# Eight-core two-layer gated cross-attention and expert block: the order of all five engines' steps redrawn, recomputed scores split into two steps, six pairs of products on zeros placed first

**Profile.** The page is one execution under the profiler, slowest core; times in us unless marked ns, Lnnn a source line. Parts: engine busy times, 40 slices in busy tenths (PEclk is TensorE's granted clock), DMA queues, the critical chain, the costliest instruction groups (busy, mean ns, idle before and its releaser), DMA issues.

```text
span 134.1 us, 3550 instructions; the slowest of 8 cores (131.6 to 134.1 us)
## 1 busy us (share of the span) xinstructions
PE 116.5 (87%) x1244; PEld 95.9 (72%) x1244; DVE 105.2 (78%) x316; ACT 56.3 (42%) x152; POOL 43.5 (32%) x82
## 2 busy tenths in 40 slices
PE   0698999938499999999999999985898999999961
PEld 0686989937277988786778777764686988787740
DVE  0056779999789898599998979699896979986661
ACT  3002045706400743230152785270818389639800
POOL 0046395990625210500202441594523000102220
PEclk9999999999959999999999999999999999999999
DMA  4999999999300000000000000000000000000022
GB/s 124 193 265 300 324 306 335 345 356 352 132 0 2 0 5 0 5 0 0 5 0 5 0 0 5 5 0 2 0 0 0 5 0 10 0 5 5 5 73 78
DMA packets 3185, 10.89 MB, mean 81 GB/s; under 512 B 352, under 2 KB 1120, under 8 KB 2912
## 3 DMA queue, kind: packets, MB, share of 16 engines
q1 hardware_dynamic: 3168, 10.67, 25.8%
HBM read 10.14 MB, written 0.52 MB: 80 GB/s over the span
## 4 chain that ended last, share of the span: by engine, by line
PE 54%; DVE 20%; POOL 9%; issue 9%; DMA 5%; DVEq 1%; SPq 1%; POOLq 0%
PE bank L881 36%; PE bank L914 6%; DMA held<-data 5%; PE bank L924 3%; PE bank L937 3%; DVE e_smx L742 3%; PE bank L886 3%; DVE a_qt L651 2%; POOL d_xn L368 2%; POOL c_xb L322 2%; DVE a_xn L636 1%; DVE b_wt L713 1%; DVE c_smx L742 1%; DVE d_wx L873 1%; POOL e_xb L322 1%
## 5 line engine op out<-in xcount | busy, mean ns | idle before, releaser
L439 ACT ACTIVATE held<-bank 128x512 f32<-128x512 f32 x32 | 16.7, 607 | 11.7 <-PE bank L927 11.7
L881 PE MATMUL bank<-held 128*128 128x128 f32 (+1 forms) x80 | 15.3, 347 | 4.5 <-DMA held<-data 4.3
L881 PEld LDWEIGHTS bank<-held 128*128 128x128 f32 x80 | 13.2, 236 | 5.4 <-DMA held<-data 5.0
L735 DVE SCALAR_TENSOR_TENSOR held<-bank,b_wt,held 128x256 f32<-128x256 f32 x32 | 15.4, 481 | 1.2
L881 PE MATMUL bank<-we_h,b_th 128*128 128x512 f32 x32 | 11.4, 437 | 2.5 <-issue 2.5
L742 DVE TENSOR_REDUCE c_smx<-bank 128x4 f32<-128x512 f32 x16 | 10.1, 678 | 1.9 <-PE bank L914 1.9
L742 DVE TENSOR_REDUCE e_smx<-bank 128x4 f32<-128x512 f32 x16 | 10.1, 680 | 1.5 <-PE bank L914 1.5
L881 PE MATMUL bank<-we_l,b_th 128*128 128x512 f32 x32 | 10.1, 395 | 0.0
L881 PE MATMUL bank<-we_h,b_tl 128*128 128x512 f32 x32 | 10.1, 395 | 0.0
L873 DVE SCALAR_TENSOR_TENSOR d_wx<-held,d_e 128x512 f32 x12 | 9.1, 773 | 0.8 <-issue 0.7
L881 PE MATMUL bank<-d_t,d_wx 128*128 128x128 f32 x64 | 8.9, 285 | 0.6 <-DVE d_wx L873 0.5
(11 more groups left out here) (168 smaller groups left out, 293.0 us busy)
## 6 DMA issues: line engine op xcount, KB each, us to landing
held<-data SPq DMA_DIRECT2D x1, 3072.0 KB, 25.5
held<-data SPq DMA_DIRECT2D x4, 512.0 KB, 12.3
held<-data SPq DMA_DIRECT2D x5, 256.0 KB, 8.6
held<-data SPq DMA_DIRECT2D x3, 384.0 KB, 7.4
held<-data SPq DMA_DIRECT2D x1, 1024.0 KB, 16.8
held<-data SPq DMA_DIRECT2D x1, 640.0 KB, 12.8
out<-e_out SPq DMA_DIRECT2D x4, 128.0 KB, 1.7
held<-data SPq DMA_DIRECT2D x1, 320.0 KB, 5.2
```

Source lines behind the costliest of these rows:

```text
L439: nc.scalar.activation(pt[s][g][:, :, :], tiles(psum(f"{s}_u{g}", t)), ACT.Exp).then_inc(sem[f"{s}_u.free"], 1)
L735: nc.vector.scalar_tensor_tensor(stream[t], psum(s[:4], t)[:, i * D:(i + 1) * D], b_wt[now][:, e:e + 1], stream[t], ALU.mult, ALU.add).the ...
L881: return nc.tensor.matmul(dst, lhs, rhs, start=k == 0, stop=k == last)
```

**Timings so far.**

| | before |
|---|---|
| median of 3 runs | 135.27 us (135.21 to 136.64) |
| the profiled execution's own time | 135.86 us |
| its span on the slowest core | 134.1 us |
| spans of the 8 cores | 131.6 to 134.1 us |
| TensorE products busy | 116.5 us (87%), 1244 |
| VectorE busy | 105.2 us (78%), 316 |
| ScalarE busy | 56.3 us (42%), 152 |
| GpSimd busy | 43.5 us (32%), 82 |
| chain that ended last | TensorE 54%, VectorE 20%, GpSimd 9%, issue 9%, DMA 5% |

**Reference program.**

```python
x = x + tanh(g_xattn[0]) * L0_xattn(layernorm(x), ctx, ctx, Wq, Wk, Wv)       # stage a
#   q, k, v projections; rotation of q and k; (q k^T * decay) v
x = x + tanh(g_ffn[0]) * L0_ffn(layernorm(x), Wg, bg, We, be)                 # stage b
#   softmax gate over 8 experts, two best kept and renormalised, sum of share * (x We^T + be)
x = x + tanh(g_xattn[1]) * L1_xattn(ctx, layernorm(x), ctx, Wk, bk, Wq, bq, Wc, bc)   # stage c
#   16 heads of 16 channels: softmax(q k^T / 4) v, then Wc
x = x + tanh(g_ffn[1]) * L1_ffn(layernorm(x), ...)                            # stages d and e
#   pooled tokens -> gate -> the 2 best of 4 experts mix Wq, Wk, Wv (d);
#   16-head softmax attention with the mixed weights, then Wo (e)
# x, ctx: (32, 128, 256) float32
```

**Patch.** The lists of all engines are written anew: some steps go from GpSimd to VectorE or the other way, the loads come in another order, and the bank table is new. The step idle goes from its place ahead of e_u.0 to the front of TensorE's list, six times, and the zeros are written by VectorE's first instruction. The steps c_u and e_u become two each: c_ua and e_ua compute the scores again, c_ub and e_ub add the products with the selection matrix; the start flag of each bank is now set on its first product alone and the stop flag on the last head's. Steps that treat half of the heads of stage e (e_va, e_vb, e_z0a and the like) are defined too, but no list names them, so they are left out below, as is ScalarE's list.

```diff
     "pe": """
-        a_k.0 a_k.1 a_k.2 a_tr.0 a_tr.1 a_q.0 a_q.1 a_v.0 a_v.1 a_v.2 a_r.0 a_r.1 a_tr.2 a_o.0 a_o.1 a_q.2 a_tr.3 a_k.3 c_k.0 a_q.3
-        b_tr.0 b_tr.1 a_v.3 b_g.0 b_g.1 a_r.2 c_k.1 b_m0.0 a_r.3 b_m1.0 b_w.0 b_w.1 a_o.2 a_o.3 b_be.0 b_be.1 b_m2.0 b_m3.0 b_m0.1
-        b_tr.2 b_tr.3 c_k.2 b_g.2 b_g.3 b_m1.1 b_m2.1 b_m3.1 c_tr.0 b_m0.2 c_q.0 b_m1.2 b_w.2 b_w.3 c_s.0 b_m2.2 c_tr.1 b_be.2
-        b_be.3 c_q.1 b_m3.2 c_s.1 b_m0.3 c_mt.0 b_m1.3 c_u.0 b_m2.3 b_m3.3 c_tr.2 c_v.0 c_mt.1 c_q.2 c_u.1 c_o.0 c_s.2 c_tr.3 c_k.3
-        c_q.3 c_v.1 d_tr.0 c_mt.2 c_s.3 c_u.2 d_h.0 c_o.1 d_lg.0 c_mt.3 c_v.2 c_u.3 d_tr.1 d_q.0 d_h.1 c_o.2 d_lg.1 c_v.3 d_k.0
-        d_v.0 d_tr.2 c_o.3 d_h.2 e_s.0 d_k.1 d_q.1 d_lg.2 d_v.1 d_tr.3 e_s.1 e_mt.0 d_h.3 idle.0 e_u.0 d_k.2 d_lg.3 d_q.2 e_mt.1
-        e_v.0 e_u.1 d_q.3 e_s.2 d_k.3 d_v.2 e_v.1 e_mt.2 e_s.3 e_u.2 e_b.3 d_v.3 e_mt.3 e_v.2 e_u.3 e_o.0 e_o.1 e_v.3 e_o.2 e_o.3
+        idle.0 idle.1 idle.2 idle.3 idle.4 idle.5 a_k.0 a_tr.0 a_k.1 a_k.2 a_tr.1 a_q.0 a_q.1 a_k.3 a_r.0 a_v.0 a_v.1 a_r.1 a_tr.2
+        a_tr.3 a_o.0 a_o.1 a_q.2 a_v.2 a_v.3 a_q.3 c_k.0 b_tr.0 b_tr.1 c_k.1 b_g.0 b_g.1 c_k.2 a_r.2 a_r.3 b_m1.0 a_o.2 a_o.3 b_w.0
+        b_w.1 b_m0.0 b_be.0 b_be.1 b_m2.0 b_m3.0 b_tr.2 b_tr.3 b_m0.1 b_g.2 b_g.3 b_m2.1 b_m1.1 b_m1.2 b_m3.1 c_tr.0 b_w.2 b_m0.2
+        c_q.0 b_w.3 b_be.2 b_m2.2 c_s.0 c_tr.1 b_be.3 b_m1.3 c_q.1 b_m3.2 c_s.1 c_mt.0 b_m0.3 c_ua.0 c_ub.0 b_m2.3 c_mt.1 b_m3.3
+        c_tr.2 c_v.0 c_q.2 c_ua.1 c_ub.1 c_o.0 c_s.2 c_tr.3 c_k.3 c_q.3 c_v.1 d_tr.0 c_mt.2 c_s.3 c_ua.2 c_ub.2 d_h.0 c_o.1 d_lg.0
+        c_v.2 c_mt.3 c_ua.3 c_ub.3 d_tr.1 c_o.2 d_h.1 d_q.0 c_v.3 d_lg.1 d_k.0 d_v.0 c_o.3 d_tr.2 e_s.0 d_h.2 d_k.1 d_lg.2 d_q.1
+        d_v.1 d_tr.3 e_s.1 e_mt.0 e_ua.0 e_ub.0 d_h.3 d_k.2 d_q.2 d_lg.3 e_v.0 e_mt.1 e_ua.1 e_ub.1 d_q.3 e_s.2 d_k.3 d_v.2 e_v.1
+        e_s.3 e_mt.2 e_ua.2 e_ub.2 e_ua.3 e_mt.3 d_v.3 e_ub.3 e_v.2 e_o.0 e_o.1 e_v.3 e_o.2 e_b.3 e_o.3
     """,
...
     "dve": """
-        a_st.0 a_ag.0 a_st.1 a_ag.1 a_st.2 a_nm.0 a_nm.1 a_k.0 a_ag.2 a_q.0 a_k.1 a_st.3 a_qa.0 a_ag.3 a_q.1 a_qa.1 a_nm.2 a_r.0
-        a_r.1 a_nm.3 a_o.0 a_o.1 b_st.0 b_st.1 b_ag.0 b_ag.1 a_k.2 a_q.2 b_nm.0 b_nm.1 a_k.3 a_q.3 a_qa.3 b_g0.0 b_g0.1 b_lo.0
-        b_g1.0 b_g1.1 a_ka.3 b_g2.0 b_g2.1 we_lo2.0 b_g3.0 b_g3.1 b_g4.0 b_g4.1 b_w0.0 b_w1.0 b_w0.1 b_w1.1 a_r.2 a_r.3 b_w2.0
-        b_w2.1 a_o.2 b_lo.1 b_st.2 a_o.3 b_ag.2 b_st.3 b_ag.3 b_be.0 b_be.1 b_m0a.0 b_m0b.0 b_m1a.0 b_m1b.0 b_nm.3 b_m2a.0 b_m2b.0
-        setup.0 b_m3a.0 b_m3b.0 warm.0 setup_rows.0 c_st.0 c_ag.0 b_g0.2 b_g0.3 b_g1.2 b_g1.3 b_g2.2 b_g2.3 b_m0a.1 b_g3.2 b_lo.2
-        c_nm.0 b_m0b.1 b_m1a.1 b_g3.3 b_g4.2 b_w0.2 b_w1.2 b_m1b.1 b_m2a.1 b_m2b.1 b_m3a.1 b_w2.2 b_m3b.1 b_g4.3 b_lo.3 b_w0.3
...
+        warm.0 a_st.0 a_ag.0 a_nm.0 a_st.1 a_ag.1 a_k.0 a_st.2 a_nm.1 a_ag.2 a_k.1 a_st.3 a_q.0 a_ag.3 a_qa.0 a_q.1 a_nm.2 a_qa.1
+        a_k.2 a_ka.2 a_r.0 a_r.1 a_k.3 a_o.0 a_o.1 b_st.0 b_st.1 a_q.2 b_ag.0 b_ag.1 we_lo1.0 b_nm.0 a_qa.2 b_nm.1 a_q.3 b_lo.0
+        b_g0.0 b_g0.1 we_lo2.0 b_g1.0 b_g1.1 b_g2.0 b_g2.1 a_r.2 a_r.3 b_g3.0 b_g3.1 b_g4.0 b_g4.1 b_w0.0 b_w1.0 b_w0.1 b_w1.1
+        b_w2.0 b_w2.1 a_o.2 b_st.2 a_o.3 b_st.3 setup.0 b_be.0 b_ag.2 b_ag.3 setup_rows.0 b_lo.1 b_be.1 b_nm.2 b_nm.3 b_m0a.0
+        b_m0b.0 b_m1a.0 b_m1b.0 b_m2a.0 b_m2b.0 b_m3a.0 b_g0.2 b_g0.3 b_g1.2 b_g2.2 b_g1.3 b_m3b.0 b_m0a.1 b_g2.3 b_lo.2 b_g3.2
+        b_g4.2 b_g3.3 b_g4.3 c_st.0 c_ag.0 b_w0.2 b_m0b.1 b_w1.2 b_w0.3 b_m1a.1 b_w2.2 b_w1.3 b_m1b.1 c_nm.0 b_m2a.1 b_m2b.1 b_m3a.1
+        b_m3b.1 c_st.1 c_ag.1 b_w2.3 b_be.2 b_lo.3 b_m0a.2 b_m0b.2 b_m1a.2 b_m1b.2 c_m0.0 c_m1.0 c_m2.0 c_m3.0 c_mh.0 b_be.3 b_m2a.2
+        b_m2b.2 b_m3a.2 c_ml.0 b_m3b.2 c_m0.1 c_m1.1 c_m2.1 c_m3.1 c_st.2 c_ag.2 c_mh.1 c_ml.1 b_m0a.3 b_m0b.3 b_m1a.3 b_m1b.3
+        b_m2a.3 b_m2b.3 b_m3a.3 b_m3b.3 c_st.3 c_z0.0 c_z1.0 c_ag.3 c_z2.0 c_z3.0 c_o.0 d_st.0 d_ag.0 c_m0.2 c_m1.2 c_m2.2 d_nm.0
+        c_m3.2 c_mh.2 c_ml.2 c_z0.1 c_z1.1 c_z2.1 c_z3.1 c_m0.3 c_m1.3 c_m2.3 d_h.0 c_m3.3 d_hb.0 c_mh.3 c_o.1 d_g0.0 c_ml.3 d_g1.0
+        d_st.1 d_g2.0 d_ag.1 d_i.0 c_z0.2 d_w0.0 c_z1.2 d_w1.0 c_z2.2 d_w2.0 c_z3.2 d_c0.0 d_c2.0 d_c1.0 d_h.1 d_b0.0 c_o.2 d_hb.1
+        d_st.2 d_b1.0 d_ag.2 c_z0.3 d_g0.1 c_z1.3 d_g1.1 c_z2.3 d_g2.1 c_z3.3 d_w0.1 d_i.1 d_c1.1 d_w1.1 c_o.3 d_w2.1 d_st.3 d_c0.1
+        d_b0.1 d_ag.3 d_h.2 d_b1.1 d_hb.2 d_c2.1 d_g0.2 e_m0.0 e_m1.0 e_m2.0 e_m3.0 d_g1.2 e_mh.0 d_g2.2 e_ml.0 d_i.2 d_w0.2 d_c1.2
+        e_m0.1 e_m1.1 d_c0.2 d_h.3 d_w1.2 d_hb.3 d_b0.2 d_w2.2 e_m2.1 d_b1.2 e_m3.1 d_g0.3 e_mh.1 d_g1.3 e_ml.1 d_g2.3 d_i.3 d_c0.3
+        d_w0.3 e_z0.0 d_w1.3 d_c2.2 d_c1.3 d_w2.3 d_b0.3 d_b1.3 e_z1.0 e_m0.2 e_m1.2 e_m2.2 e_m3.2 e_z0.1 e_mh.2 e_ml.2 e_m0.3
+        e_m1.3 e_m2.3 e_m3.3 d_c2.3 e_mh.3 e_ml.3 e_z1.1 e_z3.0 e_z2.1 e_z3.1 e_z0.2 e_z1.2 e_z3.2 e_o.0 e_o.1 e_z0.3 e_z1.3 e_z2.3
+        e_z3.3 e_o.2 e_o.3
...
     "pool": """
-        a_ve.0 a_rs.0 a_ve.1 a_rs.1 fill.0 a_ka.0 a_ka.1 a_ve.2 a_ve.3 a_rs.2 a_rs.3 select.0 b_ve.0 b_ve.1 b_rs.0 b_rs.1 a_ka.2
-        a_qa.2 we_lo0.0 we_lo1.0 we_lo3.0 b_ve.2 b_ve.3 b_rs.2 b_rs.3 b_nm.2 c_ve.0 c_xb.0 c_rs.0 c_ve.1 c_rs.1 c_nm.1 c_ve.2 c_rs.2
-        c_ve.3 c_rs.3 c_xb.1 d_ve.0 d_rs.0 d_nm.0 c_z2.1 d_ve.1 d_rs.1 d_nm.1 c_z2.2 c_xb.2 c_xb.3 d_xb.0 d_xb.1 d_ve.2 d_rs.2
-        d_nm.2 d_ve.3 d_rs.3 d_nm.3 e_z2.0 e_z2.1 d_xb.2 d_xb.3
+        a_ve.0 a_rs.0 a_ve.1 a_rs.1 a_ka.0 a_ka.1 fill.0 a_ve.2 a_ve.3 a_rs.2 a_rs.3 a_nm.3 we_lo0.0 a_ka.3 b_ve.0 b_ve.1 b_rs.0
+        b_rs.1 a_qa.3 we_lo3.0 b_ve.2 b_ve.3 b_rs.2 b_rs.3 select.0 c_ve.0 c_rs.0 c_ve.1 c_rs.1 c_nm.1 c_ve.2 c_rs.2 c_nm.2 c_xb.0
+        c_ve.3 c_rs.3 c_nm.3 c_xb.1 d_xb.0 d_ve.0 d_rs.0 c_xb.2 c_xb.3 d_ve.1 d_rs.1 d_nm.1 d_ve.2 d_rs.2 d_nm.2 d_ve.3 d_rs.3
+        d_nm.3 d_xb.1 e_z2.0 e_z2.2 d_xb.2 d_xb.3
     """,
     "sp": """
-        in_ctx0.0 in_x1.0 in_x0.0 in_x2.0 in_q.0 in_turn.0 in_v.0 in_x3.0 in_k1.0 in_rows.0 in_we1.0 in_we0.0 in_c1.0 in_we2.0
-        in_we3.0 in_vp.0 in_q1.0 in_mix.0 e_out.0 e_out.1 e_out.2 e_out.3
+        in_x0.0 in_ctx0.0 in_x1.0 in_turn.0 in_x2.0 in_q.0 in_x3.0 in_v.0 in_we0.0 in_we1.0 in_q1.0 in_we2.0 in_k1.0 in_vp.0
+        in_we3.0 in_rows.0 in_mix.0 in_c1.0 e_out.0 e_out.1 e_out.2 e_out.3
     """,
 }
 
...
-FOUR = ("c_s", "c_u", "e_s", "e_u")
+
+FOUR = {"c_s": "c_s", "c_ua": "c_u", "e_s": "e_s", "e_ua": "e_u"}
+
+GO_ON = ("c_ub", "e_ub", "e_ob", "e_oa")
...
-            def shifted(s, t):
+            def again(s, t):
 
                 keys = km[s][t % len(km[s])]
                 for j in range(GH):
                     for g in range(NG):
                         nc.tensor.matmul(psum(f"{s}_u{g}", t)[:, j * P:(j + 1) * P], keys[rows(g), j // 2, j % 2],
-                                         qt[s][t % TWO][rows(g), j // 2], start=True, stop=False, tile_position=(RG * g, 0))
+                                         qt[s][t % TWO][rows(g), j // 2], start=j == 0, stop=False, tile_position=(RG * g, 0))
+
+            def shifted(s, t):
+
+                for j in range(GH):
                     for g in range(NG):
                         ins = nc.tensor.matmul(psum(f"{s}_u{g}", t)[:, j * P:(j + 1) * P], sel[rows(g), j], mxt[s][rows(g), :],
-                                               start=False, stop=True, tile_position=(RG * g, 0))
+                                               start=False, stop=j == GH - 1, tile_position=(RG * g, 0))
                 return ins
...
-                if s in ("c_u", "e_u"):
-
-                    k = s[0]
-                    if t == 0:
-                        pe.wait_ge(sem["selected"], 1)
+                if s in ("c_ua", "e_ua"):
+
+                    k = s[0]
                     after(pe, "c_q.free" if k == "c" else "d_q.free", t + 1)
                     after(pe, "c_k.free" if k == "c" else "d_k.free", t + 1)
+                    again(k, t)
+                if s in ("c_ub", "e_ub"):
+
+                    k = s[0]
+                    if t == 0:
+                        pe.wait_ge(sem["selected"], 1)
                     pe.wait_ge(sem[f"{k}_mt.free"], t + 1)
                     shifted(k, t).then_inc(sem[f"{k}_u.full"], 1)
```

More of the change, by code:

```diff
@@ L74 @@
+        c_v.2 c_mt.3 c_ua.3 c_ub.3 d_tr.1 c_o.2 d_h.1 d_q.0 c_v.3 d_lg.1 d_k.0 d_v.0 c_o.3 d_tr.2 e_s.0 d_h.2 d_k.1 d_lg.2 d_q.1
+        d_v.1 d_tr.3 e_s.1 e_mt.0 e_ua.0 e_ub.0 d_h.3 d_k.2 d_q.2 d_lg.3 e_v.0 e_mt.1 e_ua.1 e_ub.1 d_q.3 e_s.2 d_k.3 d_v.2 e_v.1
+        e_s.3 e_mt.2 e_ua.2 e_ub.2 e_ua.3 e_mt.3 d_v.3 e_ub.3 e_v.2 e_o.0 e_o.1 e_v.3 e_o.2 e_b.3 e_o.3
     """,
     "act": """
-        a_tr.0 a_tr.1 a_v.0 a_v.1 gates.0 a_v.2 a_tr.2 a_tr.3 we_hi0.0 we_hi1.0 b_tr.0 b_tr.1 b_hi.0 we_hi2.0 b_e.0 a_v.3 b_e.1
@@ L77 @@
[L77 to L80, removed]
@@ L81 @@
-        e_p0.2 e_p1.2 e_p2.2 e_p3.2 e_mt.3 e_yb.0 e_yb.1 d_v.3 e_p0.3 e_p1.3 e_p2.3 e_p3.3 e_yb.2
+        a_tr.0 a_tr.1 a_v.0 we_hi0.0 a_v.1 a_tr.2 gates.0 we_hi1.0 a_tr.3 a_v.2 a_v.3 b_tr.0 b_tr.1 b_hi.0 we_hi2.0 c_k.0 b_e.0
```

(112 more changed lines are left out.)

**Outcome.** The edit saved 4.0% of the run time.

The kernel after takes 130.37 us, the median of four runs (129.61 to 130.68), against 135.34 us before: ratio 0.960, 95% interval 0.953 to 0.968, so 5.0 us or 4% faster. Timed once more beside the last experiments, it took 129.93 us (ratio 0.960, 0.954 to 0.965). The profiled execution took 130.19 us with a span of 128.4 us on its slowest core, the others 127.1 us and more. In some executions, of the kernel before above all, part of the cores ran at a lower granted clock and took up to 10 us longer; ratios rest on the others.

The account below looks back on a forecast made before the run. TensorE, busy for nearly the whole middle, was taken to set the end, so its idle and slow places count. 135.3 - 4 (early stall) - 1 (late gap) + 1.5 (start and new waits) = 131.8 us, range 128.8 to 135.4 us.

Parts of the forecast that it names:

- The early stall: 28 to 40 us: TensorE waits for VectorE, held up by GpSimd's low parts, then its clock falls; 4 us won.
- The term of the clock: 36 to 40 us: granted clock falls to 0.57; 1 of the 1.7 us lost there is won.
- The start: First product: x0 (193 KB) lands ahead of its 384 KB, so it starts near 5.2, not 4.35 us; 1 us lost.
- The zeros: TensorE's front: twelve products on zeros, 0.26 us each, fit ahead of the first real one only if started by 2 us.
- The late gap: 88 to 92 us: GpSimd busy throughout, TensorE 2.44 us; moving steps to VectorE and spreading sums wins about 1 of 1.56 us.
- New waits: No place named: waits that the new orders bring, charged at 0.5 us lost.
- VectorE's load: From 76 us on: VectorE takes more work and may become what TensorE waits for; part of the 137.5 us case.
- the split: Recomputed scores: splitting them changes no count of products, only when they may start; no size given.
- the strongest way to end slower: TensorE waits for loaded VectorE from 76 us, zeros outlast the first load: about 137.5 us; chance 0.12 for slower by over 1%.

Follow-up runs that it names:

- the last experiments: Against the kernel after, timed beside it: without the six pairs of zeros, 130.89 us; with we_lo3 moved from GpSimd to VectorE, 127.50 us.

**Why the prediction of the time held, and which of its terms did not.**

**Main cause.** The gain comes from work that GpSimd and VectorE no longer do at the same moment, and from loads in the order in which they are needed. With the early steps of the two engines placed as before, and all else as after, the kernel took 133.65 us instead of 130.37 us. VectorE's second instruction of the sum for the queries took 2.43 us again, where its kind takes 0.28 us in the kernel after, and TensorE idled 2.43 us behind it. With the loads in the old order it took 132.58 us, and with GpSimd's late list as before 132.04 us. The three losses (3.3, 2.2 and 1.7 us) add up to 7.2 us and not to 5.0, since the lists are fitted to each other: what one undone part costs within the new lists is not what it gave alone. TensorE's and ScalarE's new orders and the new bank table were in all of these runs, so what they give is not shown.

**The early stall (said: 3 of the 4.3 us of idle time and 1 of the 1.7 us of the lower clock are won, 4 us).** That GpSimd's low parts hold VectorE up, and VectorE TensorE, was right; the sizes were not. The 2.48 us in front of the first expert product went completely; the 1.82 us behind the gate weights stayed, at 1.84 us, because GpSimd's last low part still runs beside them. The term of the clock failed: behind that wait TensorE still ran 4 us at 0.63, and over all of the dip (0.77, 0.50 and 0.88 in the three stretches of 2 us from 32 us on) 1.7 us are lost as before. The lists had only cured one of two overlaps. With that last low part given to VectorE, where nothing overlaps it, the kernel took 127.50 us, 2.4 us less than the kernel after timed beside it (129.93 us); the gate weights took 0.48 us instead of 2.62 us, and the dip of the clock was gone.

**The start (said: x0 ahead of the first product's operands delays TensorE, 1 us lost).** This step failed, and it had the wrong sign. The delay itself came, and larger than said: with the zeros left out, the first real product started at 4.7 to 7.1 us on the sixteen cores of two profiled executions, where it starts at 4.2 to 5.3 us on those of the kernel before. But what TensorE waits for next is the normalized x. With the old load order it idled 3.23 and 1.41 us for it, and the kernel took 2.2 us more. In the kernel before, VectorE started on x at 7.75 us, in the kernel after at 3.46 us. Stage b's first transposes start 1.0 us sooner than before, at 23.21 and not at 24.24 us, and the four products of 128x256 for the last value tile (about 1 us) are already done.

**The zeros (said: twelve products at 0.26 us each fit ahead of the first real one if they start by 2 us).** The count was misread: each of the twelve products stands in the trace as two records, as the real ones do, so there are 24 at 0.22 us each. They start at 1.04 us but run until about 6.1 us, where the load of the first operands had ended TensorE's wait at 4.35 us before. They bring the full pace early: the first real products take 0.13 us each instead of the 0.26 us of before. That speed was worth little, as TensorE then waited for loads. Two comparisons with and without them gave 130.37 against 129.53 us and 129.93 against 130.89 us. So their effect is under 1 us, and its sign is open. Added alone to the kernel before they won nothing: its lowest runs took 137.3 and 137.4 us, against 135.1 us, with one core late by itself (a mean clock of 0.943) and the other seven as before.

**The late gap (said: 1 of the 1.56 us at 88 to 92 us).** The mechanism was right, the size too small. The work at 80 us was 3.8 us ahead, and stage d's keys of batch 1 are 5.8 us ahead, so 2.0 us were won between them; undoing GpSimd's late list cost 1.7 us. The term counted TensorE's idle time in one window of 4 us; the windows on either side of it had 0.58 and 0.68 us more. In the kernel before, VectorE's operand of stage d's gate (128x128) took 0.82 us beside GpSimd's sums, with TensorE idle 1.53 us behind it, and takes 0.28 us without them; the three mixes of the expert weights took 2.6 us against 2.03 us.

**New waits, VectorE's load and the split (said: 0.5 us lost, and the strongest way to end slower is a VectorE overloaded from 76 us on, 137.5 us).** This did not come, and no sum had been given for the 137.5 us. VectorE has more steps and yet 4.9 us less busy time; an instruction that is held up counts as busy for all of it, as the 2.42 us against 0.28 us show. A wait of the recomputed scores for the maxima, put back, took 131.13 us; that is 0.8 to 1.2 us more, with overlapping intervals, so it is not shown that the split wins anything.

**The sum.** By the marks in the two profiles the terms came out so: idle time 2.5 us won (3 said), clock nothing (1 said), start 1.3 us won (1 lost said), late gap 2.0 us won (1 said), new waits 0.1 us lost (0.5 said). The 1.3 us is what remains of the 3.8 us at the gate weights after the idle time. That makes 5.7 us between the spans of the two profiled executions, and 5.0 us between the medians, against the 3.5 us said. So 131.8 us was forecast and 130.37 us measured. That the forecast came this near is in part luck: 1.5 us too much for the early stall stood against 3.7 us too little for the rest.

**Why such work collides.** The Trainium skill, "SBUF — State Buffer", section "Who interferes with whom", says that a VectorE instruction with two SBUF inputs waits for a GpSimd instruction that reads SBUF, that a tensor_scalar can do so too in a two-port mode, and that the one that comes first keeps the shared ports for its whole length. The traces agree: the sum of two SBUF tables (2.42 us instead of 0.28 us) and the tensor_scalar of the gate weights (2.62 us instead of 0.48 us) ended within 0.3 us of GpSimd's subtraction, while VectorE's operations on PSUM that ran beside GpSimd's first low part did not grow, as this timeline of the kernel after shows: two of its table products took 0.75 us there, and 0.74 us at 12.64 us too.

```profile
17.06 2.37 POOL L364 TENSOR_TENSOR we_l<-held,we_h 128x1024 fp32r<-128x1024 f32 x1 [0.47 <-ACT we_h L445]
...
17.16 0.75 DVE L614 TENSOR_TENSOR a_ktab<-bank,held 128x256 f32<-128x256 f32 x2
17.91 0.88 DVE L606 SCALAR_TENSOR_TENSOR held<-bank,tg,held 128x256 f32<-128x256 f32 x2
```
